# Last stage of an attention and gating block: loop replaced by written-out rounds with other lags between its steps

## What was changed

The loop becomes straight code of 64 + 7 rounds, and every engine's list of steps gets other lags and another order. TensorE's order in round r is now the projection of tile r, the transposes of tile r-2 and the gate sums of tile r-3. The two `pow` steps of a round, one for each normalisation, become one pair of operations on two columns. Buffers get 4 or 8 slots. TensorE waits for the gate's bias only before the first gate sum, and all four `bc` rows are loaded ahead.

```diff
-    TURN, GATE, NORM, OUT = 1, 2, 3, 4
+    LONG, SHORT = 8, 4
+    TURN, GATE, GATED, SUM, NORM, OUT = 2, 3, 4, 5, 6, 7
+    ROUNDS = TILES + OUT
...
-        x2 = sb("x2", [P, 4, D])
+        x2 = sb("x2", [P, LONG, D])
...
-        gated = sb("gated4", [P, 2, D])
-        normed = sb("normed4", [P, 2, D])
+        gated = sb("gated4", [P, SHORT, D])
+        normed = sb("normed4", [P, SHORT, D])
...
         def _(pool):
...
+            def invert(q):
+
+                v = q % LONG
+                if live(q):
+                    pool.wait_ge(mom_ready[0], q + 1)
+                if live(q - SUM):
+                    pool.wait_ge(mom_ready[1], q - SUM + 1)
+                pool.tensor_tensor(var_eps[:, q % 2], mom[:, v, :, 1], eps[:, :], ALU.add).then_inc(eps_ready, 1)
+                pool.wait_ge(eps_ready, q + 1)
...
+                pool.tensor_tensor(rstd[:, v], var_eps[:, q % 2], minus_half[:, :], ALU.pow).then_inc(rstd_ready, 1)
...
-            stages = ((0, invert(0)), (NORM, invert(1)), (TURN, add_beta), (NORM, scale), (GATE, gate_bc))
-            peeled(pool, staged(stages), N)
-            rest(stages)
+            for r in range(ROUNDS):
+                if 0 <= r - 1 < TILES + SUM:
+                    invert(r - 1)
+                if live(r - OUT):
+                    scale(r - OUT)
+                if live(r - GATED):
+                    gate_bc(r - GATED)
+                if live(r - 1):
+                    add_beta(r - 1)
...
         def _(dve):
...
-            stages = ((0, first), (TURN, low), (NORM, add_x2), (0, moments(0)), (OUT, add_up), (NORM, moments(1)),
-                      (0, normalise), (NORM, normalise2))
-            peeled(dve, staged(stages), N)
-            rest(stages)
+            for r in range(ROUNDS):
+                if live(r):
+                    first(r)
+                if live(r - SUM):
+                    add_x2(r - SUM)
+                if live(r):
+                    first_stats(r)
+                if live(r - SUM):
+                    second_stats(r - SUM)
+                if live(r - TURN):
+                    low(r - TURN)
+                if live(r):
+                    moments(0, r)
+                if live(r - SUM):
+                    moments(1, r - SUM)
+                if live(r - 1):
+                    normalise(r - 1)
+                if live(r - NORM):
+                    normalise2(r - NORM)
+                if live(r - OUT):
+                    add_up(r - OUT)
...
         def _(pe):
...
+            def gates(m):
+                u = m % 2
+                if m == 0:
+                    pe.wait_ge(bias_ready, 1)
+                    pe.wait_ge(const_ready, 7)
                 pe.wait_ge(lo_ready, m + 1)
...
-            pe.wait_ge(bias_ready, 1)
-            pe.wait_ge(const_ready, 6)
-            stages = ((0, project), (TURN, turn), (GATE, gates))
-            peeled(pe, staged(stages), N)
-            rest(stages)
+            for r in range(ROUNDS):
+                if live(r):
+                    project(r)
+                if live(r - TURN):
+                    turn(r - TURN)
+                if live(r - GATE):
+                    gates(r - GATE)
```

More of the change, by code:

```diff
@@ L1181, in gate_all @@
     sem = lambda name: ctx.enter_context(nc.semaphore(name))
-    N = CHUNKS // 2
-    R = 2 * RT
-    TILES = N * R
-    TURN, GATE, NORM, OUT = 1, 2, 3, 4
+    TILES = CHUNKS * RT
+    LONG, SHORT = 8, 4
+    TURN, GATE, GATED, SUM, NORM, OUT = 2, 3, 4, 5, 6, 7
+    ROUNDS = TILES + OUT
     with ctx:
@@ L1191, in gate_all @@
         beta = sb("beta4", [P, D])
-        x1 = sb("x1", [P, 4, D])
-        x1_beta = sb("x1_beta", [P, 4, D])
-        x2 = sb("x2", [P, 4, D])
+        x1 = sb("x1", [P, SHORT, D])
+        x1_beta = sb("x1_beta", [P, LONG, D])
+        x2 = sb("x2", [P, LONG, D])
         x2T_hi = sb("x2T_hi", [P, 2, KC, P], F32R)
@@ L1197, in gate_all @@
         gate = sb("gate4", [P, 2, D])
-        gated = sb("gated4", [P, 2, D])
-        normed = sb("normed4", [P, 2, D])
-        result = sb("result4", [P, 4, D])
+        gated = sb("gated4", [P, SHORT, D])
+        normed = sb("normed4", [P, SHORT, D])
+        result = sb("result4", [P, SHORT, D])
         stats = sb("stats4", [P, 2, 6])
[L1202 to L1205, removed]
+        mom = sb("mom4", [P, LONG, 2, 2])
+        var_eps = sb("var_eps4", [P, 2, 2])
+        rstd = sb("rstd4", [P, LONG, 2])
+        minus_half = sb("minus_half4", [P, 2])
         eps = sb("eps4", [P, 2])
-        bc_in = sb("bc_in4", [P, 2, D])
+        bc_in = sb("bc_in4", [P, B, D])
         ps_y = pb("ps_y", [P, 2, D])
@@ L1216, in gate_all @@
         mom_ready = [sem(f"mom_ready4{w}") for w in range(2)]
-        eps_ready = [sem(f"eps_ready4{w}") for w in range(2)]
-        rstd_ready = [sem(f"rstd_ready4{w}") for w in range(2)]
+        eps_ready, rstd_ready = sem("eps_ready4"), sem("rstd_ready4")
         x2_ready, turned, hi_ready, lo_ready = sem("x2_ready4"), sem("turned4"), sem("hi_ready4"), sem("lo_ready4")
@@ L1221, in gate_all, with live @@
         bias_hi_ready, bias_ready = sem("bias_hi_ready4"), sem("bias_ready4")
-        bc_loaded = [sem(f"bc_loaded4{p}") for p in range(2)]
+        bc_loaded = sem("bc_loaded4")
         sum_ready, normed_ready = sem("sum_ready4"), sem("normed_ready4")
         scaled_ready, result_ready = sem("scaled_ready4"), sem("result_ready4")
-        stored = [sem(f"stored4{p}") for p in range(4)]
+        stored = [sem(f"stored4{p}") for p in range(SHORT)]
         block = ctx.enter_context(nc.Block())
         out_rows = out.rearrange("b (r p) d -> p (b r) d", p=P)
[L1230 to L1244, removed]
+        def live(m):
+            return 0 <= m < TILES
         @block.sync
@@ L1249, in _ @@
                 sp.dma_start(dst[:, :], vec.partition_broadcast(P)).then_inc(vec_loaded, 16)
[L1251 to L1257, removed]
-                    sp.wait_ge(x1_ready, RT * (n - 1))
[L1259 to L1279, removed]
@@ L1281, in _, with store @@
-            load_bc_chunk(0, 0)
-            stages = ((0, load), (OUT, store), (GATE, load_bc))
-            peeled(sp, staged(stages), N)
-            rest(stages)
+            load_chunk(sp, 1, 1, x, att_scr, attT, x_in, loaded)
+            for b in range(B):
+                sp.dma_start(bc_in[:, b], bc_scr[b:b + 1, :].rearrange("o d -> (o d)").partition_broadcast(P))\
+                    .then_inc(bc_loaded, 16)
+            def store(m):
+                sp.wait_ge(result_ready, m + 1)
+                sp.dma_start(out_rows[:, m:m + 1, :].rearrange("p o d -> p (o d)"), result[:, m % SHORT])\
+                    .then_inc(stored[m % SHORT], 16)
@@ L1285, in _ @@
+            for r in range(ROUNDS + 1):
+                n = r // RT + 1
+                if r % RT == 0 and 2 <= n < CHUNKS:
+                    sp.wait_ge(x1_ready, RT * (n - 1))
+                    load_chunk(sp, n, n % 2, x, att_scr, attT, x_in, loaded)
+                if live(r - OUT - 1):
+                    store(r - OUT - 1)
             for s in stored:
-                sp.wait_ge(s, 16 * TILES // 4)
+                sp.wait_ge(s, 16 * TILES // SHORT)
         @block.gpsimd
         def _(pool):
+            pool.memset(mom[:, :, :, :], 1.0).then_inc(const_ready, 1)
@@ L1293, in _ @@
             pool.memset(pick[:, :].bitcast(F32), 0.0).then_inc(const_ready, 1)
-            pool.wait_ge(const_ready, 4)
+            pool.wait_ge(const_ready, 5)
             for row in (0, 32):
                 pool.memset(pick[row:row + 1, :].bitcast(F32), 1.0).then_inc(const_ready, 1)
-            pool.wait_ge(const_ready, 6)
-            pool.wait_ge(vec_loaded, 48)
[L1300 to L1332, removed]
-            stages = ((0, invert(0)), (NORM, invert(1)), (TURN, add_beta), (NORM, scale), (GATE, gate_bc))
-            peeled(pool, staged(stages), N)
-            rest(stages)
+            def invert(q):
[6 more added lines that the diff above has]
+                pool.wait_ge(eps_ready, q + 1)
+                if q >= LONG:
+                    pool.wait_ge(x2_ready, q - LONG + 1)
+                if q - LONG - SUM >= 0:
+                    pool.wait_ge(normed_ready, q - LONG - SUM + 1)
+                pool.tensor_tensor(rstd[:, v], var_eps[:, q % 2], minus_half[:, :], ALU.pow).then_inc(rstd_ready, 1)
@@ new lines, in add_beta, with gate_bc @@
+            def add_beta(m):
+                pool.wait_ge(x1_ready, m + 1)
+                if m >= LONG:
+                    pool.wait_ge(result_ready, m - LONG + 1)
+                pool.tensor_tensor(x1_beta[:, m % LONG], x1[:, m % SHORT], beta[:, :], ALU.add).then_inc(x1_beta_ready, 1)
+            def gate_bc(m):
+                pool.wait_ge(gate_ready, m + 1)
+                if m == 0:
+                    pool.wait_ge(bc_loaded, 16 * B)
+                if m >= SHORT:
+                    pool.wait_ge(normed_ready, m - SHORT + 1)
```

(127 more changed lines are left out.)

## What the kernel has to compute

```python
x = x + attention(layernorm(x)) @ Wo            # 16 heads
h = layernorm(x)                                # eps 1e-5
# bc: one row per sequence, from the last token of h, through a four-step recurrent MLP
out = h + sigmoid(h @ gate_w + gate_b) * bc
x = x + (layernorm(out, eps=1e-6) * out_gamma + out_beta)
```

## Where the time went without the edit

| what | value |
|---|---|
| time, median of 3 runs | 3708.18 us (3707.55 to 3711.28) |
| the profiled execution: its own time, and its span | 3710.85 us, 3709.1 us |
| TensorE busy over the span | 3362.6 us (91%) |
| VectorE, GpSimd, ScalarE busy over the span | 2398.6, 1990.3, 1545.8 us |
| first instruction of `gate_all` (a memset on GpSimd) | 3161.85 us from the span's start |
| last matmul of the last stage starts | 3690.82 us |
| last VectorE operation of the last stage starts | 3705.91 us |

### Its profile

How to read it: one execution, slowest core, us unless ns; L and a number is a source line. 1 busy time by engine, 2 the same in 40 slices (tenths; PEclk the granted TensorE clock), 3 DMA queues, 4 the chain that set the end, 5 groups by cost and what they waited for, 6 DMA issues and landing times. The chain is left out here.

```text
span 3709.1 us, 55551 instructions
## 1 busy us (share of the span) xinstructions
PE 3362.6 (91%) x19692; PEld 2037.6 (55%) x19692; DVE 2398.6 (65%) x5244; ACT 1545.8 (42%) x3153; POOL 1990.3 (54%) x1597
## 2 busy tenths in 40 slices
PE   8999998999999999999999999999999975777886
PEld 6888885445554545555554555554554521566664
DVE  4333335777767777777677777777777713577776
ACT  2222222455555555555555555555555540111111
POOL 0000004467566675666657756667566550477776
PEclk9999997999999999999999999999999987999998
DMA  4545546121322313223223133232221013443332
GB/s 176 187 170 189 189 170 157 47 72 40 75 65 63 81 45 75 61 58 76 56 73 75 36 79 71 53 81 55 71 64 49 21 45 144 137 142 133 123 137 74
DMA packets 213004, 344.72 MB, mean 93 GB/s; under 512 B 19829, under 2 KB 56693, under 8 KB 212265
## 3 DMA queue, kind: packets, MB, share of 16 engines
q1 hardware_dynamic: 212776, 341.76, 31.1%
HBM read 205.37 MB, written 134.23 MB: 92 GB/s over the span
## 5 line engine op out<-in xcount | busy, mean ns | idle before, releaser
L773 ACT ACTIVATE probs<-ps_scores 128x512 f32<-128x512 f32 (+3 forms) x2560 | 1241.1, 535 | 1108.0 <-PE ps_scores L825 506.8
L628 POOL TENSOR_TENSOR probs<-probs 128x1024 f32<-128x1024 f32 (+2 forms) x640 | 1227.8, 1939 | 605.4 <-PE ps_top L883 605.4
L681 DVE TENSOR_REDUCE maxima<-ps_side 128x1 f32<-128x512 f32 x1536 | 988.5, 678 | 300.1 <-PE ps_side L846 298.6
L846 PE MATMUL ps_side<-k_stack,q_stack 96*128 96x512 f32 (+3 forms) x2560 | 1074.2, 424 | 94.0 <-DVE maxima L681 53.2
L825 PE MATMUL ps_scores<-q_stack,k_stack 98*128 98x512 f32 (+3 forms) x2560 | 978.8, 388 | 14.6 <-ACT probs L773 13.5
L825 PEld LDWEIGHTS ps_scores<-q_stack,k_stack 98*128 98x128 f32 x2560 | 486.2, 190 | 339.9 <-issue 176.8
L846 PEld LDWEIGHTS ps_side<-k_stack,q_stack 96*128 96x128 f32 x2560 | 498.6, 195 | 312.0 <-DVE maxima L681 171.7
L678 DVE CUSTOM_DVE_ANT_0 ps_side<-ps_side,mask_qk 128x128 f32<-128x128 f32 (+3 forms) x1024 | 494.9, 494 | 157.3 <-PE ps_side L846 156.2
L883 PE MATMUL ps_top<-probs,v_in 128*32 128x512 f32 (+3 forms) x5120 | 545.3, 544 | 0.0
L894 PE MATMUL ps_bottom<-probs,ones 128*32 128x512 f32 (+1 forms) x2560 | 308.9, 554 | 2.4 <-POOL probs L628 2.4
L147 POOL TENSOR_TENSOR var_eps<-moments,eps 128x4 f32<-128x4 f32 x16 | 3.2, 200 | 498.1 <-DVE moments L166 498.1
(11 more groups left out here) (162 smaller groups left out, 4094.7 us busy)
## 6 DMA issues: line engine op xcount, KB each, us to landing
qk_scr<-qk_out SPq DMA_DIRECT2D x128, 512.0 KB, 2.8
q_stack<-qk_scr SPq DMA_DIRECT2D x192, 256.0 KB, 5.1
k_stack<-qk_scr SPq DMA_DIRECT2D x192, 256.0 KB, 5.0
x_in<-in_L_attn_x SPq DMA_DIRECT2D x32, 1024.0 KB, 10.1
att_scr<-att_out SPq DMA_DIRECT2D x64, 512.0 KB, 3.1
attT<-att_scr SPq DMA_DIRECT2D x32, 1024.0 KB, 8.1
v_scr<-v_out SPq DMA_DIRECT2D x64, 256.0 KB, 2.0
v_in<-v_scr SPq DMA_DIRECT2D x16, 1024.0 KB, 8.3
```

The source lines that it names most:

```text
L628: pool.tensor_tensor(probs[:, one, hs, w0:CH], probs[:, one, hs, w0:CH], probs[:, other, hs, w0:CH], ALU.add).then_inc(pair_summed, 1)
L681: nc.vector.tensor_reduce(to, scores, AX.X, ALU.max).then_inc(side_read, 1)
L773: nc.scalar.activation(probs[:, probs_buffer(p, half), h, w0:CH], ps_scores[:, n % BANKS, w0:CH], ACT.Exp, scale=SCALE).then_inc(probs_rea ...
L846: nc.tensor.matmul(ps_side[:, u.bank, 0:width], q_stack[0:QK_ROWS, c, h, tb * P:(tb + 1) * P], k_stack[0:QK_ROWS, par, h, sc * CH:sc * CH ...
```

## Expected

It took a chain across engines as the bound, TensorE waiting for VectorE's normalisation and VectorE for `pow`. 109 us from rounds, about 5 at the start, perhaps 8 back: net about 105, giving 3603 us, range 3585 to 3645.

## Measured

Change in run time: -3.4%.

The changed kernel takes 3579.7 us (median of 4 runs, 3577.41 to 3584.9) against 3709.05 us before (4 runs, 3707.55 to 3711.28): a ratio of 0.9656, 95% interval 0.9645 to 0.9668, or 129 us less. The profiled execution took 3577.98 us, its span is 3576.3 us.

The account below looks back on a forecast made before the run.

Parts of the forecast that it names:

- TensorE becomes the bound: Last stage: a round should be what TensorE has to issue, with VectorE fitting beside it.
- the saving a round: Last stage: 64 rounds were to save 1.7 us each, 109 us in all.
- the tail: End of the last stage: the last tile trails further, giving perhaps 8 us back.
- that wait should go: TensorE's idle time before each tile's transposes, until VectorE has normalised that tile, 1.6 us a round, should go.
- VectorE's wait for `pow`: Last stage before the change: VectorE itself waits for GpSimd's `pow`, part of the chain across engines; no size given.
- a round should be 6.3 to 6.5 us: Last stage, TensorE: the round of 8.1 us less a wait of 1.6 to 1.8 us.
- The earlier start: Stage start: TensorE no longer waits for the bias (10.25 us idle), worth about 5 us.
- needs 5.1 to 6.0 us: VectorE's time in a round of the last stage, 6.0 us before, less if the second normalisation shrinks.
- the second normalisation shrinks: VectorE: its 1.44 us, against 0.55 for the first, should shrink because GpSimd's next long step now waits for it.
- The way to end slower that it feared: Both normalisations collide with GpSimd (2.9 us, not 2.0), VectorE keeps waits over 1.5 us a round: about 3745 us.
- GpSimd loses one pair of small operations: GpSimd, last stage: one pair of small operations fewer; no saving in us given.

## Looking back

### Why the prediction was wrong

The forecast was 3603 us, in a range of 3585 to 3645; measured were 3579.7, below the range. The direction, and that TensorE becomes the bound, were right; the sum was 23 us short. Some 14 us of that lie in the saving a round and some 9 in the tail. Why TensorE had to wait was seen only in part.

**The main cause.** Before, VectorE and GpSimd are tied in a ring. Each runs its steps in a fixed order, and the product that GpSimd makes last in a round is what VectorE's add needs early in the next. One round of the kernel before, of both engines (start, duration in us, [idle before]):

```profile
3402.97 0.69 DVE L1382 TENSOR_TENSOR gated<-gated,x 128x512 f32<-128x512 f32 x1 [0.84 <-POOL gated L1327]
...
3404.55 0.61 POOL L1307 TENSOR_TENSOR eps_var<-mom,eps 128x1 f32<-128x1 f32 x1 [1.71 <-DVE mom L1361]
...
3406.94 1.45 DVE L1392 TENSOR_SCALAR normed<-gated,mom,rstd 128x512 f32<-128x512 f32 x1 [0.50 <-POOL rstd L1310]
...
3408.47 1.30 POOL L1332 TENSOR_TENSOR normed<-normed,gamma 128x512 f32<-128x512 f32 x1 [0.36 <-DVE normed L1392]
...
3409.73 1.28 POOL L1327 TENSOR_TENSOR gated<-gate,bc_in 128x512 f32<-128x512 f32 x1
...
3411.15 0.69 DVE L1382 TENSOR_TENSOR gated<-gated,x 128x512 f32<-128x512 f32 x1 [0.83 <-POOL gated L1327]
```

After the add come the statistics and moments, for which GpSimd's `pow` waits; after `pow` the second normalisation, then GpSimd's scale, the next tile's gate product, and the next add: 8.18 us from add to add, with no step of TensorE in it. TensorE follows and idles. In the changed kernel `pow` takes the moments of the round before, and scale the normalisation of the round before, so once around takes two rounds. In the steady stretch a gate product is ready 3.7 to 5.4 us before its add starts, where it was 0.03 to 0.14 us. VectorE waits for GpSimd nowhere in 300 us, and the round falls to what TensorE has to issue, 6.15 us; 123.4 us of the 132.8 between the two profiled spans lie in the 63 rounds from the first to the last gate sum.

Two runs take a distance out of the changed kernel, and each loses the whole gain. With the add one tile earlier, in the round of its gate product, once around is a round again, 8.31 us, and the kernel took 3702.71 us. With the normalisations put back into the round of their `pow` it took 3745.88 us. There VectorE's own round of 8.94 us bounds, and less of it is waiting (1.16 us for `pow`) than holding: three operations that meet GpSimd's take 4.80 us where the changed kernel's means sum to 1.92. With only the add moved a tile later in the kernel before, it took 3690.13 us, a ratio of 0.9954. Whether TensorE's new order is needed as well, beside the longer distances, was not run.

**"TensorE transposes a tile whose normalisation began a round earlier, so that wait should go."** Half right. The wait went, but TensorE's own order did not take it away. With the transposes of two tiles ago and the gate sums of three tiles ago alone, the kernel took 3692.88 us, and the idle time moved from the transposes to the gate sums. The prediction named VectorE's wait for `pow`; it overlooked the largest one, 0.81 us a round, for the gate product, and with it the ring.

**The mis-sized term: "a round should be 6.3 to 6.5 us", 1.7 us saved.** A round with a projection in it measured 6.15 us, and from the first gate sum to the last the mean fell from 8.01 to 6.05 us: 123.4 / 63 = 1.96 us saved, 14 us more in all than the 109 of the prediction. The idle time ahead of the transposes, 75.9 us in 47 rounds or 1.6 a round, was too small a measure, for two reasons. In five of these rounds TensorE ran a few us at the lower of its two clock levels, 1.2 GHz in place of 2.4: its matmuls started 0.43 us apart, not 0.23, and the mean granted clock from 3420 to 3440 us was 0.91, after rounds in which TensorE had idled 1.7 to 1.9 us each. That filled the wait, to 0.2 us or none, and left the round at 8.0 to 8.2 us. The other 42 rounds have a mean wait of 1.79 us. And the ends of matmuls are modelled. Before, one round's last projection and first transpose are these:

```profile
3510.36 0.39 PE L1443 MATMUL ps_y<-wg_hi,attT 128*128 128x512 f32 x1
3512.57 0.33 PE L1453 MATMUL ps_t<-ident,x 128*128 128x128 f32 x1 [1.83 <-DVE x L1368]
```

In the changed kernel they are these:

```profile
3401.69 0.39 PE L1422 MATMUL ps_y<-wg_hi,attT 128*128 128x512 f32 x1
...
3401.92 0.60 PE L1431 MATMUL ps_t<-ident,x 128*128 128x128 f32 x4
```

From start to start that is 2.21 us against 0.23: 1.98 us lost in this round, where the record's idle column says 1.83. The 1.79 us and these 0.15 make 1.94, near the 1.96 measured.

**"The last tile trails further, perhaps 8 us back."** Nothing came back: from the last tile's gate sums to the end it took 20.4 us, 21.0 before, and from the last matmul of the last projection 33.2, 36.1 before. The extra rounds are nearly empty. The earlier start, put at 5 us, measured 5.4 at the first gate sum; the first projection starts 0.04 us after the stage's first instruction, where it took 7.69.

**VectorE "needs 5.1 to 6.0 us", and the second normalisation shrinks.** Both numbers were right: 313.95 us in 59.9 rounds are 5.2 us, and that normalisation fell from 1.44 to 0.54 us. The reason given was not, so the size came right by luck. The prediction had GpSimd's next long step, the scale, wait for the second normalisation; in the changed kernel the scale waits for nothing in 300 us. The normalisation now meets a short step that gives way: one starts at 3400.22 us and takes 0.53, GpSimd's `pow` starts at 3400.43 and takes 1.49, where 0.70 is its time undisturbed. The prediction did not see that the hold would pass to other operations, `pow` (a mean of 1.12 us) and the add, now 1.14 us. The way to end slower that it feared, both normalisations held by GpSimd, is what the kernel with the normalisations put back shows, with 1.51 and 1.52 us and 3745.88 us in all.

**"GpSimd loses one pair of small operations."** True and worth nothing: with the joined `pow` taken apart again the changed kernel took 3580.05 us. The straight code alone took 3697.07, a ratio of 0.998. What the deeper buffers and the later wait for the bias bring was not run by itself; the 5.4 us at the start are read from the two traces.

### What to carry to other kernels

When two engines pass a tile to and fro within a round, add the durations and waits once around that ring; if they make the round, the engine that idles most, here TensorE, only follows, and giving it more lag moves its idle time. Choose the lags so that once around takes two rounds, and look at every hand-off: one lag shortened by a tile brought the old round back. Then look which operations of the two engines meet, since holding can cost more than the wait that was removed. Measure the idle time of a pipelined engine from start to start, in a gap and without one, and not by the end that the profile models.

### What the runs showed of the hardware

A VectorE operation that starts just after a GpSimd one can last until shortly after that has ended, and its record shows this as duration, not as a wait. In the changed kernel with the normalisations put back beside their `pow`, the first normalisation starts at 3400.52 us and lasts 1.51 us, 0.29 us past the end of GpSimd's scale at 3401.74; later in the same round the add of x2, with GpSimd idle, takes 0.67. It struck the normalisations (0.51 to 1.52 us) and, unexpectedly, the adds whose two inputs both lie in SBUF (0.66 to 1.78); the sum of a PSUM and an SBUF tensor stayed at 0.67 to 0.69 us in all of these traces. GpSimd is held in turn: `pow` on two columns took 0.70 us in that kernel and 1.50 in the one with the add put back, where VectorE's second normalisation and last add ran beside it.

The Trainium skill, "SBUF — State Buffer", section "SBUF: two separate sides", says that VectorE and GpSimd share one pair of ports as an exclusive lock, which a VectorE operation wants if it runs in a two-port mode, or has two SBUF inputs while the GpSimd operation reads SBUF, and that the loser blocks fully. The durations above agree in which operations are held; that a held normalisation ends 0.29 us past GpSimd's operation, and not the 0.51 that it takes alone, is left open here. So busy time of these two engines is no measure of the work: with the joined `pow` of the changed kernel taken apart again both were busy for over 97 of 100 us, and the kernel was as fast (3580.05 us).
